# Three branch hints in TensorE's first pass of a batched Gram-triangle kernel

### What is the reference?

```python
# dense_features: (2048, 64, 128) float32
_IU, _JU = np.triu_indices(64, k=1)
gram = jnp.einsum('bfd,bgd->bfg', dense_features, dense_features)
return gram[:, _IU, _JU]            # (2048, 2016) float32
```

### What was edited?

A register that always holds 0 is compared with 0 at three places of the loop body, all ahead of the products; the branch that is taken on "not equal" is never taken. Its target is a label inside the products: `second_part`, `third_part` and `fourth_part`. Each of these branches carries a hint, and the place where the hint is given stands two or three lots earlier, in a block that only the first pass (s == 0) enters. The products are cut at the three labels; their order and their operands are the same as before.

```diff
+            (never,) = nc.alloc_registers("never", engines=[pe.engine])
+            pe.reg_mov(never, 0)
+
+            def hint_in_first(s):
+                with pe.If(s == 0):
+                    pe.reg_mov(never, 0)
+                    at = pe.mark_branch_hint_location()
+                return at
+
+            def never_to(part, hint):
+                here = f"short_of_{part}"
+                pe.br_ne(never, 0, on_true=part, on_false=here).branch_hint(hint)
+                nc.switch_bb(here)
+
+            def part_begins(name, turn):
+                pe.br(name)
+                nc.switch_bb(name, parent=turn)
+
+            SECOND_PART, THIRD_PART, FOURTH_PART = LOT * 3 // 4, LOT // 4, LOT * 3 // 4
             pe.wait_ge(ident_ready, 1)
             flip_lots(0, range(0, 1))
             with pe.Fori(0, SETS) as s:
-                flip_lots(s, range(1, LOTS - 1))
+                turn = nc.cur_bb
+                hint = hint_in_first(s)
+                flip_lots(s, range(1, 3))
+                never_to("second_part", hint)
+                hint = hint_in_first(s)
+                flip_lots(s, range(3, 6))
+                never_to("third_part", hint)
+                hint = hint_in_first(s)
+                flip_lots(s, range(6, LOTS - 1))
                 first_half_ready(s)
                 flip_lots(s, range(LOTS - 1, LOTS))
-                products(0, range(0, LOT))
+                never_to("fourth_part", hint)
+                products(0, range(0, SECOND_PART))
+                part_begins("second_part", turn)
+                products(0, range(SECOND_PART, LOT))
                 second_half_ready(s)
-                products(1, range(0, PART))
+                products(1, range(0, THIRD_PART))
+                part_begins("third_part", turn)
+                products(1, range(THIRD_PART, PART))
                 second_bank_free(s)
-                products(1, range(PART, LOT))
+                products(1, range(PART, FOURTH_PART))
+                part_begins("fourth_part", turn)
+                products(1, range(FOURTH_PART, LOT))
                 for n in range(BANKS):
                     flip(s + 1, n)
```

### What did one profiled run look like?

One profiled execution on the slowest core, in us unless ns is written; L12 is line 12 of the kernel. 1 busy time (PEld: TensorE's weight loads), 2 busy tenths in 40 slices (PEclk: granted clock), 3 DMA queues, 4 the chain that ended last, 5 costly groups with the idle time before them and its releaser, 6 DMA issues.

```text
span 232.8 us, 20757 instructions
## 1 busy us (share of the span) xinstructions
PE 212.5 (91%) x9224; PEld 207.4 (89%) x9224; DVE 174.4 (75%) x674; ACT 122.6 (53%) x242; POOL 67.0 (29%) x485
## 2 busy tenths in 40 slices
PE   2992699999999999999999999999999999999950
PEld 2972699999999999999999999999999999999940
DVE  0221269697979889796979798897969797988974
ACT  2550165573819284655739193746557391937440
POOL 1000007060432507070614325070706133150720
PEclk9997699999999999999999999999999999999996
DMA  6999039999999999999999999999999999998044
GB/s 232 397 413 392 15 115 335 425 368 371 420 414 421 408 420 407 415 404 420 389 401 405 415 408 409 415 411 406 404 413 398 413 410 411 403 402 337 6 177 177
DMA packets 21180, 83.83 MB, mean 360 GB/s; under 512 B 2352, under 2 KB 2608, under 8 KB 21168
## 3 DMA queue, kind: packets, MB, share of 16 engines
q1 hardware_dynamic: 21168, 83.70, 90.8%
HBM read 67.17 MB, written 16.52 MB: 359 GB/s over the span
## 4 chain that ended last, share of the span: by engine, by line
PE 89%; issue 3%; DMA 3%; DVE 2%; ACT 1%; SPq 0%; DVEq 0%
PE flip_ps L203 49%; PE wide_ps L221 27%; PE narrow_ps L227 14%; DMA x_rows<-x_dram 3%; DVE triangles L325 2%; ACT x_flipped L271 1%; SPq L151 0%; DVE columns L313 0%; DVE corner L336 0%; DVEq L44 0%; DVE triangles L349 0%; DVE corner L334 0%
## 5 line engine op out<-in xcount | busy, mean ns | idle before, releaser
L203 PE MATMUL flip_ps<-ident,x_rows 128*128 128x128 f32 x1032 | 119.8, 277 | 5.1 <-DMA x_rows<-x_dram 4.5
L203 PEld LDWEIGHTS flip_ps<-ident,x_rows 128*128 128x128 f32 x1032 | 114.7, 142 | 6.8 <-issue 4.7
L140 POOL COPY triangles<-corner 128x7 f32<-128x7 f32 (+30 forms) x479 | 66.3, 198 | 159.4 <-DVE corner L336 159.4
L271 ACT ACTIVATE x_flipped<-flip_ps 128x512 f32<-128x512 f32 x192 | 101.4, 599 | 14.8 <-PE flip_ps L203 14.7
L221 PE MATMUL wide_ps<-x_flipped 128*32 128x63 f32 x4096 | 93.9, 223 | 6.6 <-issue 6.6
L221 PEld LDWEIGHTS wide_ps<-x_flipped 128*32 128x32 f32 x4096 | 88.5, 114 | 9.8 <-issue 9.8
L227 PE MATMUL narrow_ps<-x_flipped 128*32 128x31 f32 x4096 | 92.5, 195 | 0.0
L227 PEld LDWEIGHTS narrow_ps<-x_flipped 128*32 128x32 f32 x4096 | 91.2, 112 | 0.0
L325 DVE STREAM_TRANSPOSE triangles<-columns 128x64 f32<-128x64 f32 x496 | 73.8, 209 | 2.2
L313 DVE COPY columns<-wide_ps 128x504 f32<-128x504 f32 x64 | 43.7, 683 | 34.8 <-PE wide_ps L221 33.3
L280 ACT ACTIVATE columns<-narrow_ps 128x496 f32<-128x496 f32 x32 | 18.7, 586 | 87.7 <-PE narrow_ps L227 87.7
(11 more groups left out here) (3 smaller groups left out, 0.3 us busy)
## 6 DMA issues: line engine op xcount, KB each, us to landing
x_rows<-x_dram SPq DMA_DIRECT2D x128, 512.0 KB, 7.7
out_dram<-triangles SPq DMA_DIRECT2D x15, 1008.0 KB, 8.9
out_dram<-triangles SPq DMA_DIRECT2D x1, 444.0 KB, 2.5
out_dram<-triangles SPq DMA_DIRECT2D x1, 316.0 KB, 3.0
out_dram<-triangles SPq DMA_DIRECT2D x1, 248.0 KB, 2.7
x_rows<-x_dram SPq DMA_DIRECT2D x1, 64.0 KB, 5.7
```

Of the source, the lines that this page charges most:

```text
L140: m = pool.tensor_copy(*packed(parity, c))
L203: t = pe.transpose(flip_ps[:, at:at + P], x_rows[:, n // BANKS, j, :], ident[:, :])
L271: act.activation(*flips_of(n), ACT.Copy).then_inc(flip_by_act, 1)
```

### How long did it take before?

| what | value |
|---|---|
| median of 3 runs | 234.27 us |
| the profiled execution's own time | 234.61 us |
| its span in the trace | 232.8 us |
| TensorE matmul busy | 212.5 us (91%) |
| VectorE busy | 174.4 us (75%) |
| ScalarE busy | 122.6 us (53%) |
| GpSimd busy | 67.0 us (29%) |
| instruction queues | 12 packets, 0.14 MB |
| chain that ended last | PE 89%, issue 3%, DMA 3%, DVE 2%, ACT 1% |

### What did the forecast say?

TensorE was taken to set the pace. Shrinking the first pass's products from 15.0 to 5.7 us gave 234.3 - 9.3 = 225.0; 0.7 us back for a late page and branches made 225.7 us, range 224.6 to 230.5.

### What happened to the run time?

Faster: a run takes 1.0% less time than it did.

The changed kernel took 232.13 us, the median of 12 runs (231.44 to 232.88), against 234.32 us for the kernel before in the same sessions (12 runs, 233.63 to 236.37). The ratio is 0.990, with a 95% interval from 0.988 to 0.992, so the gain is 2.2 us. The profiled execution spans 230.7 us, 2.1 us less than before.

A forecast was written before the change was run, and what follows sets the result against it.

The forecast's parts named there:

- three "issue" gaps: First-pass products: TensorE waits of 4.35, 0.70 and 1.61 us, 6.66 together, read as first arrival at new program pages.
- The half clock behind the long gap: First-pass products: granted clock 0.50 after the long gap, one page taking 2.76 us against 1.42 at the second pass's pace.
- the branches cost little: Each of 16 passes: skipped blocks and untaken branches among or just behind transposes are covered by TensorE's queue.
- if all three are there in time, the gaps go and the clock never falls: First-pass products: with all three hinted pages early, they shrink from 15.0 to 5.7 us, 9.3 us less.
- 0.7 us taken back for a late page and the branches: Allowance of 0.7 us for the last-named page arriving a microsecond or two late and for the blocks and branches.
- the naming of the pages at about 8 us and later: First pass: the change names the three pages while TensorE is still transposing, from about 8 us on.
- the inputs of the next pass would not stand in for the gap: End of first pass: next pass's inputs should cause no replacement wait, the queue having emptied long before 30.81 us.

### Why was the prediction right in direction and wrong in size?

**Main cause.** The kernel became 2.2 us faster because one page of TensorE's program, the fourth, was fetched ahead of the products; the two other hints brought nothing. (A page is 256 instructions, which travel as one packet of 16,384 bytes. The three hints name the third, the fourth and the fifth page of TensorE's program, and TensorE enters all three during the products.) With the second hint alone the kernel took 231.75 us, the time of the whole change (232.13), while with no hint but all branches it took 234.44. The forecast was 225.7 us, within 224.6 to 230.5, which had all three pages arrive.

**What held.** The three "issue" gaps of 4.35, 0.70 and 1.61 us in the first pass were read as first arrivals at new pages of the program. The trace's instruction packets confirm it: each gap ends 1.3 to 1.5 us behind such a packet, and the gaps stand 256 records apart. The half clock behind the long gap was read rightly too: before, the third page took 2.76 us at a granted clock of 0.50, which is TensorE's lower level of 1.2 GHz, and with 4.35 us of idleness before it; in the changed kernel the third and the fourth page ran at full clock, two pages in 2.96 us. But it is no cost beside the gaps while the next page is still on its way: with only a hint that fetched nothing, the fourth page ran at half clock and the fifth was entered 3.33 us behind it, and in another such run it ran at full clock and the fifth was entered 3.57 us behind it. That the branches cost little was right: with all of them and no hint the ratio is 1.002 (0.999 to 1.005), and the second pass takes 12.83 us with them and 12.82 without. They may not be quite free. In the three kernels that have the branches but no early fetch, 11 of 30 executions took over 235.6 us, and in the kernel before it was 1 of the 37 beside them; none of the 11 was traced.

**The step that failed: "if all three are there in time, the gaps go and the clock never falls", 9.3 us less, with 0.7 us taken back for a late page and the branches.** I treated three hints as three independent fetches, the last late by a microsecond or two. Only one of the three pages came early. Waits of 2.44 and 1.78 us stayed in the products of the first pass, and their first 2.90 us ran at a granted clock of 0.52. I had also put the naming of the pages at about 8 us and later; the hints were executed at 4.67, 8.53 and 12.32 us. The runs showed three limits instead.

- *The first hint has no effect where it stands.* Given alone at 4.67 us it left the first packet at 18.8 us, as without hints. Moved behind the third lot, to 8.28 us, the same target was fetched at 12.94 us and its stall vanished; the fourth page's hint, which works at 8.84 us, did nothing when given at 4.65 us. So it is the place or the moment. Another fetch in its way is not seen: the traces reach back 10.9 us or more before the first instruction and have no packet of TensorE's instruction queue ahead of 12.9 us. What about it is wrong the runs don't tell.
- *The third hint is lost when the others are given too.* Given alone, its page was fetched at 15.96 us and the stall at the fifth page was gone. In the changed kernel it was executed at 12.32 us, before the second hint's packet (13.04 to 14.11 us), no packet of its own followed, and the fifth page stalled 1.78 us. A hint that comes while another fetch is still on its way is dropped: that reading is my inference from the times. The second hint is the likely one to have lost it, since the first alone fetched nothing, but no run gave just two hints together.
- *Pages come one at a time, and slowly while the loads run.* From a hint that worked to its packet it took 4.5 to 4.7 us (8.53 to 13.04, 8.84 to 13.56, 8.28 to 12.94, 11.36 to 15.96), all with the DMA engines full. The packet takes 1.1 us, and a waiting TensorE goes on 1.4 us later, so a hinted page costs some 7 us in that stretch, an estimate from these three. The transposes and the products up to the third page last from 8 to 17.4 us, which is room for one such fetch and not for three. Without a hint a page's packet began 2.8 to 3.5 us behind the entry to the page before it in that stretch. With the third hint alone it began 7.2 us behind: the hinted page's packet went first, the third page's followed 4.9 us behind its end, at 21.98 us instead of 18.87 with no hint, the stall at the third page grew from 3.92 to 8.07 us, and the kernel took 235.60 us.

**Where the 2.2 us lie.** Up to the start of the third page the change loses 22.44 - 21.94 = 0.50 us. From there to the start of the fifth page it takes 27.19 - 22.44 = 4.75 us where the kernel before took 29.41 - 21.94 = 7.47, a gain of 2.72: the fourth page's 0.70 us of waiting is gone and both pages run at full clock, while the wait for the fifth page is a little longer. The rest of the pass takes 1.46 instead of 1.40 us. Together 2.72 - 0.50 - 0.06 = 2.16 us, the 2.1 us between the spans. In the forecast's terms, the products of the first pass were to shrink from 15.0 to 5.7 us; they went from 15.02 to 11.54, and they began 1.32 us later (17.11 instead of 15.79), which the forecast had put at nothing.

**Data lots.** The prediction expected that the inputs of the next pass would not stand in for the gap, and they did not: the next transposes run their 7.14 us without a wait. It did not speak of the first pass's own last lot, and in the changed kernel's profiled execution that one landed late: 15 of its 16 parts were there at 14.28 us and the last at 15.79, and TensorE waited 1.81 us. Whether the instruction packet of 13.04 to 14.11 us held it up stays open. With the third page's packet at nearly the same time (12.94 to 14.04 us) the last part landed at 14.10 us, with the second hint alone and a packet at 13.56 us at 14.64, and in the kernel before, with no such packet, at 14.47. It matters little. TensorE must wait for the third page anyway, which was entered only 0.50 us later than before, and the kernel with the second hint alone, where the lot was not late, took the same time within the intervals (ratios 0.990 from 0.985 to 0.994, and 0.990 from 0.988 to 0.992).

**Which page is fetched early hardly matters.** With the only hint naming the third page instead of the fourth, in the same place behind the third lot, the kernel took 232.12 us. The long stall, 3.9 us with no hint, was avoided completely, and a stall of 4.26 us took its place one page later. One page gained is one fetch gained. I had expected that stall at about 5 us and the time near 233.

### What carries over to other kernels?

Stalls at the first arrival at new pages of a program can be taken away, but what they are worth is set by the chain of fetches, which go one after another behind the data traffic, and not by the sum of the gaps. Here the stalls were what a fetch took beyond the run of the page before it, so a faster run of that page alone would have lengthened the stall. Count how many fetch times fit into the stretch that is meant to hide them, and spend them on the page that is needed next: a fetch for a later page held the next one up by 3.1 us here. Run each hint alone before believing in it, since of three hints here only the second did any good, and the third alone made the kernel slower (235.60 us, ratio 1.0045, interval 1.002 to 1.007).

### What did the runs show of the hardware?

- A page of TensorE's program is one packet of 16,384 bytes, 256 instructions. Pages fetched in the first pass stay for the rest: 4 packets in each of the two kernels, none after 32 us.
- In the first pass, while the DMA engines run empty, a page costs 3.5 to 4.0 us from entering the page before it to entering it (21.94 to 25.40, 25.40 to 29.41 us; 3.3 to 4.4 us in the other traces, where the page before had been waited for too), which is longer than the 1.4 us that the page runs at full clock.
- An untaken branch with its block is hidden behind the transposes: the steady pass takes 12.83 us with three of them and 12.82 without.
- Deciding the hinted branch doesn't cancel the fetch: with the second hint alone the branch was executed, and not taken, at 12.82 us, and the packet began at 13.56.
- A hint at the head of the loop, 4.7 us into the span, was without effect with two different targets. The cause stays open.
